# The second attention and the second expert layer of a two-layer block in one interleaved program

### What does this kernel compute?

```python
def _L1_attn_ref(x, Wv, bv, Wo, bo):          # 16 heads of 8, q = k = v
    p = (jnp.einsum('bsd,ed->bse', x, Wv) + bv).reshape(b, s, h, dk).transpose(0, 2, 1, 3)
    scores = jnp.einsum('bhqd,bhkd->bhqk', p, p) / math.sqrt(dk)
    out = jnp.einsum('bhqk,bhkd->bhqd', jax.nn.softmax(scores, axis=-1), p)
    return jnp.einsum('bsd,ed->bse', out.reshape(b, s, h * dk), Wo) + bo
...
def _L1_ffn_ref(x, gate_w, gate_b, w0, b0, w1, b1, w2, b2):   # 8 experts, top 2
    top_v, top_i = jax.lax.top_k(xt @ gate_w.T + gate_b, TOP_K)
    h0 = jnp.einsum('td,ehd->eth', xt, w0) + b0[:, None, :]
    h1 = jnp.einsum('td,ehd->eth', xt, w1) + b1[:, None, :]
    out_all = jnp.einsum('eth,edh->etd', h0 * jax.nn.silu(h1), w2) + b2[:, None, :]
    ...
    out = (softmax(top_v)[:, :, None] * sel).sum(axis=1)
...
x = x + _L0_attn_ref(xn, ...) + _L0_ffn_ref(xn, ...)
xn = _layernorm(x, axis=-1)
x = x + _L1_attn_ref(xn, ...) + _L1_ffn_ref(xn, ...)     # x: 4 x 1024 x 128, f32
```

### Which lines change?

The expert layer's 16 units for a tile are laid into the 32 steps of two attention groups: an even step computes h1 of a unit and projects an earlier one down, an odd step computes h0. The four heads of a group lie in four strips of 32 partitions (24 rows of data, two for the maxima), so that each score product contracts over 24 or 26 rows in a strip of its own. Only PA holds the scores that wait for an exponential; PB and one bank of PC hold the raw scores whose maxima are taken, now in alternation two units in one VectorE instruction and one unit in another; the other bank of PC and one of PD belong to the expert layer. The products with V stand behind the first pair of scores of a step. The projection down is one f32 product where it was three fp32r products, with no split of its input; the gates are read back from memory on all partitions and applied on GpSimd; L and R come from copies in memory laid out in strips. In the diff PB, PC and PD are named by `bank(2)` to `bank(7)`.

Sizes and the sequence of slots:

```diff
-    LAG, LAG1 = 3, 4
-    TURN, TURN1 = LAG + 2, LAG1 + 2
-    PROJECT_AT = 11
+    LAG, LAG1 = 3, 2
+    TURN = LAG + 2
+    SUMS_AT, REC_AT, ON_AT, PROJECT_AT, TURN_OUT_AT = 3, 5, 9, 7, 11
...
-    MAXIMA = 2 * 4 * HG * (N // TB)
-    CARRY = 16
-    SLOTS, T1, T0 = MAXIMA + 2, CARRY + 3, CARRY + 36
-    PRO, PRO_T0 = MAXIMA - CARRY + 1, 38
...
+    UNITS = 4 * HG * (N // TB)
+    CYCLE = 22
+    TURN_AT = 1
+    CARRY = 8
+    SLOTS = 2 * CYCLE
+    PRO = 2 * CYCLE - CARRY - 1
     SLOTS_END = CARRY + 1
+    T1, T0, PRO_T0 = CARRY + TURN_AT, CARRY + CYCLE + TURN_AT, CYCLE - 1 + TURN_AT
...
-    MR = 3 * HG * DK
+    MR = 3 * DK
...
+        def first_unit(pos):
+            return 0 if pos == 0 else 3 * (pos // 2) + (-1 if pos % 2 == 0 else 1)
+        def unit_of(u):
+            return u // (HG * (N // TB)), u // HG % (N // TB), u % HG
...
+        def slots_of(k, kind):
+            n = SLOTS if kind == "body" else SLOTS_END
+            return range(min(SLOTS * k // 16, n), min(SLOTS * (k + 1) // 16, n))
```

SyncE, loads of L and R:

```diff
             def load_lr(g, par):
-                for r, (l, q) in enumerate(((phd, phd), (phd, pld), (pld, phd))):
-                    sp.dma_start(R[par][HG * DK * r:HG * DK * (r + 1), :].bitcast(F32),
-                                 q[bass.ds(g * 32, 32), :]).then_inc(sem["lr"], 16)
-                    for j in range(HG):
-                        rows = slice(HG * DK * r + DK * j, HG * DK * r + DK * j + DK)
-                        sp.dma_start(L[par][rows, j, :].bitcast(F32), l[bass.ds(g * 32 + j * DK, DK), :]).then_inc(sem["lr"], 16)
+                for dst, scratch in ((L, lsc), (R, rsc)):
+                    sp.dma_start(dst[par][:].bitcast(F32), scratch[bass.ds(g * HG, HG), :, :].rearrange("h r n -> (h r) n")
+                                 ).then_inc(sem["lr"], 16)
```

GpSimd, the gates:

```diff
+            def gated(n, p):
+                e = p // 2
+                pool.wait_ge(sem["ah"], nth_free(n * U1, p))
+                if p % 2 == 0:
+                    pool.wait_ge(sem[f"gh{e % GBS1}"], n * (E1 // GBS1 * 16) + 16 * (e // GBS1 + 1))
+                pool.wait_ge(sem["dn1"], nth_free(n * U1, p - 2))
+                pool.tensor_tensor(HF1[p % 2][:], AH[p % 2][:], GB1[e % GBS1][:], ALU.mult).then_inc(sem["hf1"], 1)
```

VectorE:

```diff
+                if kind == "two":
+                    nc.vector.tensor_reduce(MX[gp][:, half, u:u + 2], PB[:].rearrange("p (b k) -> p b k", k=TB),
+                                            AX.X, ALU.max).then_inc(sem["red"], 1)
                 else:
-                    e = (g + ahead) * 2 + u
-                    dve.wait_ge(sem["m_w"], e * 32 + 32)
-                    cp(MH[u][:], mb[0:HG * 4, 0:P]).then_inc(sem["mhi"], 1)
-                    dve.wait_ge(sem["mhi"], nth(e))
-                    tt(ML[u][:], mb[0:HG * 4, 0:P], MH[u][:], ALU.subtract).then_inc(sem["red"], 1)
+                    nc.vector.tensor_reduce(MX[gp][:, half, u:u + 1], bank(4), AX.X, ALU.max).then_inc(sem["red"], 1)
...
+            def activated(u0, p):
+                dve.wait_ge(sem["s1"], nth_free(u0, p))
+                dve.wait_ge(sem["hf1"], nth_free(u0, p - 2))
+                dve.wait_ge(sem["h0"], nth_free(u0, p))
+                nc.vector.scalar_tensor_tensor(
+                    out=AH[p % 2][:], in0=bank(5), scalar=COL1[:, 2 + p:3 + p], in1=S1[p % 2][:],
+                    op0=ALU.add, op1=ALU.mult).then_inc(sem["ah"], 1)
...
+            def two_groups(i, first, last):
+                for par in range(2):
+                    g = i * 2 + par
+                    kind = "body" if par == 0 or not last else "end"
+                    for k in range(16):
+                        mine = slots_of(k, kind)
+                        for idx in mine[0:1]:
+                            slot(g * SLOTS + (PRO + idx), (idx, kind), g, par)
+                        if k % 2 == 1:
+                            activated(i * U1, 8 * par + k // 2)
+                        for idx in mine[1:]:
+                            slot(g * SLOTS + (PRO + idx), (idx, kind), g, par)
```

ScalarE:

```diff
                 for pair in range(2):
                     act.wait_ge(sem["sc"], nth_free(s * 2, 2 * k + pair))
                     act.wait_ge(sem["av"], s + (k - 1 + AV0))
-                    fn(EX1[(2 * k + pair) % 4][:], (PA, PB)[pair][:], ACT.Exp, scale=SCALE).then_inc(sem["exq"], 1)
+                    fn(EX1[(2 * k + pair) % 4][:], PA[:], ACT.Exp, scale=SCALE).then_inc(sem["exq"], 1)
...
+            def silu_half(u0, p):
+                act.wait_ge(sem["h1"], nth_free(u0, p))
+                act.wait_ge(sem["ah"], nth_free(u0, p - 2))
+                fn(S1[p % 2][:], bank(5), ACT.Silu, bias=COL1[:, 2 + U1 + p:3 + U1 + p]).then_inc(sem["s1"], 1)
...
+            def two_groups(i, first, last):
+                for par in range(2):
+                    g = i * 2 + par
+                    for k in range(16):
+                        p = 8 * par + k // 2
+                        if k < 15 or par == 0 or not last:
+                            exps(g * 16, k + 1)
+                        if k % 2 == 0:
+                            silu_half(i * U1, p)
```

TensorE:

```diff
-                    pe.wait_ge(sem["m_r"], g * 32 + 16 * (half + 1))
-                pe.wait_ge(sem["exq"], nth_free(g * 32, 2 * (k - 1) + pair))
+                    pe.wait_ge(sem["m_r"], g * 64 + 32 * (half + 1))
+                pe.wait_ge(sem["exq"], nth_free(g * 32, 2 * k + pair - 1))
                 for jj in range(2):
-                    last = mm((PA, PB)[pair][:, TB * jj:TB * jj + TB], L[par][0:MR + 2 * HG, 2 * pair + jj, P * kc:P * kc + P],
-                              R[par][0:MR + 2 * HG, TB * half:TB * half + TB], start=True, stop=True)
+                    r = slice(32 * (2 * pair + jj), 32 * (2 * pair + jj) + MR + 2)
+                    last = mm(PA[:, TB * jj:TB * jj + TB], L[par][r, P * kc:P * kc + P],
+                              R[par][r, TB * half:TB * half + TB], start=True, stop=True)
                 last.then_inc(sem["sc"], 1)
...
             def pslot(x, idx, g, par):
-                kind, u, ahead = seq_of(idx)
+                kind, half, u, ahead = seq_of(idx)
                 gp = (par + ahead) % 2
-                mb = slot_bank(idx)
-                if not (idx[1] == "pro" and idx[0] < 3):
-                    pe.wait_ge(sem["red"], nth_free(x, -3))
-                if kind == "max":
-                    if u == 0:
-                        pe.wait_ge(sem["lr"], (g + ahead) * (15 * 16) + 16 * (2 * HG + 15))
-                    c, j, h = u // 8, (u % 8) // 2, u % 2
-                    mm(mb, L[gp][0:MR, j, P * c:P * c + P], R[gp][0:MR, TB * h:TB * h + TB],
-                       start=True, stop=True).then_inc(sem["mx"], 1)
-                else:
-                    pe.wait_ge(sem["neg"], nth((g + ahead) * 2 + u))
-                    tr(mb[0:HG * 4, 0:P], MN[gp][:, u, :], IDN[:]).then_inc(sem["mx"], 1)
-            def group(g, par, kind):
-                n_slots = SLOTS if kind == "body" else SLOTS_END
-                for k in range(16):
-                    mine = range(min(SLOTS * k // 16, n_slots), min(SLOTS * (k + 1) // 16, n_slots))
-                    cuts = [mine[0:1], mine[1:2], mine[2:-1], mine[max(2, len(mine) - 1):]]
-                    for part in range(4):
-                        for idx in cuts[part]:
-                            pslot(g * SLOTS + (PRO + idx), (idx, kind), g, par)
-                        if part == 2:
-                            products(g, k, par)
-                        elif part < 2 and k < 15:
-                            scores(g, k + 1, par, part)
-                        elif part < 2 and kind == "body":
-                            scores(g + 1, 0, 1 - par, part)
+                if idx[1] == "pro" and idx[0] == 1:
+                    pe.wait_ge(sem["red"], nth_free(x, -1))
+                elif not (idx[1] == "pro" and idx[0] < 3):
+                    pe.wait_ge(sem["red"], nth_free(x, -2))
+                if kind == "turn":
+                    pe.wait_ge(sem["neg"], nth((g + ahead) * 2 + half))
+                    tr(bank(4)[0:HG * 4, 0:P], MN[gp][:, half, :], IDN[:]).then_inc(sem["mx"], 1)
+                    return
+                if half == 0 and u == 0:
+                    pe.wait_ge(sem["lr"], (g + ahead) * 32 + 32)
+                for v in range(2 if kind == "two" else 1):
+                    c4, h, j = unit_of(u + v)
+                    r = slice(32 * j, 32 * j + MR)
+                    c = 4 * half + c4
+                    last = mm(bank(2 + v if kind == "two" else 4), L[gp][r, P * c:P * c + P],
+                              R[gp][r, TB * h:TB * h + TB], start=True, stop=True)
+                last.then_inc(sem["mx"], 1)
...
+            def gate_half(i, p):
+                c = slice(P * p, P * p + P)
+                tok = bass.ds(i * TB, TB)
+                pe.wait_ge(sem["ah"], nth_free(i * U1, p - 1))
```

(212 more changed lines are left out.)

290 lines of the change are left out of this document (96 added, 194 removed).

### What does the profiler show before the change?

How to read it: one execution, slowest core, us unless ns; L and a number is a source line. 1 busy time by engine, 2 the same in 40 slices (tenths; PEclk the granted TensorE clock), 3 DMA queues, 4 the chain that set the end, 5 groups by cost and what they waited for, 6 DMA issues and landing times.

```text
span 1847.5 us, 30685 instructions
## 1 busy us (share of the span) xinstructions
PE 1714.0 (93%) x8040; PEld 1094.0 (59%) x8040; DVE 1500.0 (81%) x2845; ACT 1084.1 (59%) x1458; POOL 103.3 (6%) x64
## 2 busy tenths in 40 slices
PE   4686779999999768999999999999999999999999
PEld 3554568767777464555555555555555537777776
DVE  6877689988888877788888888888888838888887
ACT  2222358877777541566666666666666675554544
POOL 0221100000000125000000000000000000000000
PEclk8888889999999866899999999999999999999999
DMA  6000179898898711000000000000000101101000
GB/s 186 9 6 9 36 150 163 173 168 173 167 173 170 167 64 46 25 31 30 30 24 30 30 29 30 30 28 22 21 25 30 30 13 26 25 24 25 18 18 18
DMA packets 89307, 114.15 MB, mean 62 GB/s; under 512 B 34768, under 2 KB 45344, under 8 KB 88880
## 3 DMA queue, kind: packets, MB, share of 16 engines
q1 hardware_dynamic: 89264, 113.65, 27.2%
HBM read 96.48 MB, written 16.52 MB: 61 GB/s over the span
## 4 chain that ended last, share of the span: by engine, by line
PE 60%; DVE 1%; issue 0%; ACT 0%; ACTq 0%
PE PD L1293 14%; PE PC L1307 11%; PE PA L1280 7%; PE PB L1280 7%; PE PD L1307 4%; PE PC L320 2%; PE PA L320 2%; PE PA L322 2%; PE PC L322 2%; PE PB L320 2%; PE PA L321 2%; PE PC L321 2%; PE PB L321 2%; PE PB L322 2%; DVE MX L853 1%; PE PD L1384 1%
## 5 line engine op out<-in xcount | busy, mean ns | idle before, releaser
L853 DVE TENSOR_REDUCE MX<-PC 128x1 f32<-128x512 f32 x704 | 459.1, 682 | 104.0 <-PE PC L1307 104.0
L1042 ACT ACTIVATE EX<-PA 128x1024 f32<-128x1024 f32 x256 | 262.0, 1023 | 283.8 <-PE PA L1280 255.4
L1307 PE MATMUL PC<-R,L 96*128 96x512 f32 x704 | 296.1, 446 | 2.7 <-ACT GTT L1034 2.0
L1293 PE MATMUL PD<-EX,VA 128*32 128x512 f32 x2048 | 273.7, 606 | 0.6 <-ACT EX L1042 0.6
L1042 ACT ACTIVATE EX<-PB 128x1024 f32<-128x1024 f32 x256 | 260.5, 1018 | 0.2 <-PE PB L1280 0.2
L1307 PEld LDWEIGHTS PC<-R,L 96*128 96x128 f32 x704 | 128.4, 193 | 181.5 <-DVE MX L853 163.0
L853 DVE TENSOR_REDUCE MX<-PD 128x1 f32<-128x512 f32 x320 | 217.7, 680 | 19.1 <-PE PD L1307 19.1
L755 DVE TENSOR_TENSOR HF<-SU,GB 128x512 f32<-128x512 f32 x256 | 176.9, 691 | 48.8 <-DMA GB<-gd 27.5
L992 ACT ACTIVATE HH<-HF 128x512 fp32r<-128x512 f32 (+1 forms) x264 | 165.2, 626 | 31.2 <-DVE HF L755 28.1
L735 DVE TENSOR_TENSOR HL<-HF,HH 128x512 fp32r<-128x512 f32 (+1 forms) x264 | 180.4, 684 | 1.0 <-ACT HH L992 0.2
L1082 ACT ACTIVATE S<-PA,COL 128x512 f32<-128x512 f32 x128 | 88.1, 688 | 150.6 <-PE PA L322 150.6
(11 more groups left out here) (250 smaller groups left out, 2691.6 us busy)
## 6 DMA issues: line engine op xcount, KB each, us to landing
GB<-gd SPq DMA_DIRECT2D x512, 128.0 KB, 6.2
od<-OSB SPq DMA_DIRECT2D x32, 256.0 KB, 2.0
R<-phd SPq DMA_DIRECT2D x32, 128.0 KB
L<-phd SPq DMA_DIRECT2D x128, 32.0 KB
WUL_RAW<-in_w_up SPq DMA_DIRECT2D x1, 2080.0 KB, 10.4
X<-in_x SPq DMA_DIRECT2D x4, 512.0 KB, 7.2
W1R<-in_w SPq DMA_DIRECT2D x2, 1024.0 KB, 6.0
phd<-PH SPq DMA_DIRECT2D x4, 512.0 KB, 2.7
```

Source lines behind the costliest of these rows:

```text
L853: nc.vector.tensor_reduce(MX[gp][:, half, j, c4, h:h + 1], mb, AX.X, ALU.max).then_inc(sem["red"], 1)
L1042: fn(EX1[(2 * k + pair) % 4][:], (PA, PB)[pair][:], ACT.Exp, scale=SCALE).then_inc(sem["exq"], 1)
L1293: last = mm(bank(7)[32 * j:32 * j + 32, :], VA[par][:, kc, j, :], EX1[(2 * k + j // 2) % 4][:, TB * (j % 2):TB * (j % 2) + TB], start=(kc ...
L1307: mm(mb, L[gp][0:MR, j, P * c:P * c + P], R[gp][0:MR, TB * h:TB * h + TB], start=True, stop=True).then_inc(sem["mx"], 1)
```

### What were the times without the change?

| what | value |
|---|---|
| time, median of 3 runs | 1862.73 us |
| time of the profiled execution | 1849.35 us |
| its span | 1847.5 us |
| PE busy | 1714.0 us (93%) |
| DVE (VectorE) busy | 1500.0 us (81%) |
| ACT (ScalarE) busy | 1084.1 us (59%) |
| POOL (GpSimd) busy | 103.3 us (6%) |
| PE on the chain that ended last | 60% of the span |
| mean granted TensorE clock | 0.951 of full speed |

### What happened to the run time?

The kernel now needs 22.9% more time.

The changed kernel takes 2294.9 us (median of 4 runs, 2278.89 to 2327.66); the kernel before, in runs beside it, 1863.39 us (1860.74 to 1864.94). The ratio is 1.2289, 95% interval 1.2189 to 1.2389: 23% slower. The ratio leaves out the run of 2327.66 us, over 1.5% above the fastest, and is therefore not 2294.9 / 1863.39. The profiled execution has a span of 2281.3 us and a mean granted TensorE clock of 0.772, where the kernel before has 0.951.

A forecast was written before the change was run, and what follows sets the result against it. TensorE was taken to bound: 3.5 us a step, with 0.25 added to the 3.1 us chain through PA, 3.75; 256 steps take 960 us. 1863 - 1101 + 960 + 15 gave 1737, predicted as 1735 us, 1665 to 1810.

The forecast's parts named there:

- its sum for a step: Interleaved step, TensorE: scores 0.56, products with V 1.1, maxima 0.7, three fp32r products 0.7, projection 0.5, given as 3.5 us.
- this chain: PA alone carries the scores: per pair 0.42 us scores, 0.1 handover, 1.02 exponential, a closed chain of 3.1 us a step.
- 0.28 us for such a pair: Score products on TensorE: two strips of rows assumed to run side by side, an estimated 0.28 us a pair.
- The forecast's way to a slower kernel: Two strips of rows run one after the other: 0.18 us more for 3.4 pairs, 4.35 us a step, about 1890 us.
- the 0.25 us added for lateness: Interleaved step: TensorE comes late to parts of the closed chain through PA, so 0.25 us is added, giving 3.75 us.
- the forecast of 3.75: Interleaved stage: 3.75 us a step, 960 us for 256 steps, in place of 1,101 us for attention and experts together.
- 15 us were forecast for the end: End of kernel: heads and output of the last tile, formerly hidden, add some 15 us of loads and stores.
- the 652 records it counted: Attention before: 652 records of pair A's scores, four a step, in 500 us: 163 steps of 3.07 us each.
- an estimated 1.2: VectorE in the interleaved stage: a reduction of two units takes 1.2 us; VectorE, at 3.0 us a step, does not bound.

### Why was the prediction wrong?

**The main cause: alternating Silu and Exp on ScalarE.** The interleaving puts one Silu of the expert layer between the exponentials of every second attention step. ScalarE then loads its tables twice per two steps, 255 times 1.283 us. With Identity in place of Silu, and all else as changed, the loads are gone and the kernel takes 1829.6 us (0.9877 of the kernel before, measured beside it) instead of 2294.9 (1.2289). By these ratios, times the 1863.4 us of the kernel before, that is 449 us of difference, more than the whole loss of 427 us. The forecast of 1735 us (1665 to 1810, faster at 0.90) was wrong in direction because its sum for a step listed TensorE, VectorE and the two exponentials, and put the Silu (0.69 us) and the loads at nothing, without a reason. The profile of the kernel before has a load of 1.28 us at the line of that very Silu:

```profile
L1082 ACT ACT_TABLE_LOAD x1 | 1.3, 1283 | 0.0
```

There it comes once, at the start of the expert layer, since that layer holds no exponential.

The Trainium skill, page "ScalarE: Activation LUTs", section "What ACT_TABLE_LOAD costs", gives 1283 ns for a load, the same for every set, and a drain of 1380 ns beside it; its rules for kernel authors say to do all of one set before switching. The 1283 ns agree with the trace. A drain of that size does not show: Silu starts 0.01 us behind the end of its load (1522.54 + 1.28 to 1523.83), and the load 0.02 us behind the end of the exponential before it (1521.49 + 1.03 to 1522.54).

**Loads cost more than their own time, in two ways.** First, they lie open. One PSUM tensor carries all scores, so scores, exponential and next scores form a closed chain; while ScalarE loads, TensorE cannot write ahead and later waits 1.22 us. A load also starts only when the scores that its exponential waits for are there (start us, duration us, engine, line, operation, and in brackets the idle time before it and what ended it):

```profile
1514.90 1.28 ACT L1078 ACT_TABLE_LOAD   x1 [2.04 <-PE PA L1321]
```

ScalarE had been idle for 2.04 us before this one. The forecast saw this chain (scores, exponential, next scores: 3.1 us a step) and named it as a danger, but closed it without the loads. In the kernel before, with two tensors for the scores, the same number of loads forced by a one-column Silu cost only 90 us (1942.3 against 1852.7), and ScalarE was busy 99% of the attention; in the changed kernel it is busy 64% of the stage (914 of 1420 us) and waits for scores in most of the rest. That the single tensor makes this difference is read from the traces; no run changed it alone, and nothing waited for the one-column Silu either.

**Second, TensorE's clock falls.** In the stage the granted clock is 0.72 on average: it goes back and forth between the two levels, 1.2 and 2.4 GHz (0.50 from 1510 to 1515 us, 0.99 from 1516 to 1536, 0.78 from 1537 to 1560). Two runs show that this follows from the waits. Without loads it is 1.00. With all loads kept and four matmuls without use in every odd step, placed in the wait, it is 1.00 too, and the kernel takes 2025.5 us (1.0881 of the kernel before): 262 us faster by doing more. So 449 us split into at least 262 us of clock and at most 187 us of loads in the chain; what the four matmuls cost lies in the second part. The forecast took every TensorE duration from stretches at clock 1.00 and gave no chance to another. The page "TensorE: Matmul & The Clock Gate" of the Trainium skill (Part 1) says the gate follows how busy the array has been lately; the two runs agree.

**Strips of rows were under-priced.** The score products lie in strips of 32 partitions so that two of them run side by side, and the forecast took 0.28 us for such a pair. Measured in the run with Identity: about 0.43 us where a full-height product follows, less where strips follow (the scores start 0.09 us behind a pair of the maxima's products, in the median from 1000 to 1500 us). The order of the program, products with V right behind the first pair of scores and the gate or value half behind the second, makes both pairs pay about that (0.42 and 0.40 us on average). Moving one slot of maxima (raw scores for VectorE to reduce, in strips too) next to the scores took 41 us off (0.9877 to 0.9655 of the kernel before). The forecast's way to a slower kernel, that two strips run one after the other (4.35 us a step), did not come: a pair took 0.50 us, as one product does.

The trace of the run with Identity shows where its step of 4.10 us goes, by the distances between the starts of TensorE's instructions from 1000 to 1500 us: scores 0.88 us a step (forecast 0.56), products with V 1.08 (1.1), slots of maxima 0.61 (0.7), three fp32r products 0.88 (0.7), projection down 0.56 (0.5), the rest 0.08 (none). TensorE is idle for 0.10 us of it, and the chain that ended last passes through no exponential there. So it is TensorE's own work that fills this step, and not the chain through PA with the 0.25 us added for lateness; the forecast's terms, which add to 3.56 us and not 3.5, were short by 0.54 us, 0.32 of it for scores. Over the whole stage (first scores at 759.9 us, last at 1797.5) a step takes 4.06 us: 256 x 0.31 = 79 us more than the forecast of 3.75. The rest of the kernel takes 41 us more than before, where 15 us were forecast for the end; its stage begins at 759.9 us, where the kernel before begins its attention at 743.8. That makes 1842 us of the forecast's 1737, beside 0.9877 x 1863.4 = 1840 us measured.

**What was right.** Both stages did become one, and without the loads the interleaved kernel is 1.2% faster than before, with the moved slot 3.5%. Both times stand with Identity in the place of Silu; no run reaches them with the function that the reference has. The forecast called the 652 records it counted those of one pair of scores; they are of both, and at four a step its 3.07 us hold. VectorE did not bound (0.71 of the stage even without loads), and a reduction over two units took 1.22 us against an estimated 1.2.

### What carries over to other kernels?

Before two stages are interleaved, list the functions of ScalarE in each: if they alternate where they did not before, count a table load (1.28 us here) for each change, in the chain and not in the average. Then ask what a new short, regular wait of TensorE does to its clock; a stage with PE at 93% busy can hide it, since matmuls at half clock count as busy for longer (615 ns for a score product, 485 in the run with Identity), and the granted clock is the row to read first. Products in strips of rows did better here when they stood one behind the other, away from full-height ones.

### What did the runs show of the hardware?

- Matmuls added into a short wait paid for themselves: 512 fp32r matmuls more, 262 us less. Short waits, up to 1.2 us in the steps shown, went with a mean granted clock of 0.72; with that wait filled it was 1.00.
- Two products in different strips of rows start together, and a further strip pair 0.11 us later in the stretch shown (0.27 us in the median behind a single strip product); a full-height product behind them starts at 0.43 us. At half clock the distance to the full-height product is 0.72 us in the chain of the changed kernel.
- A table load starts within 0.03 us of the exponential's end when nothing else is awaited, but one that belongs to an exponential stands behind that exponential's wait. In the changed kernel 88 us of idle time before such loads were waits for scores. Whether a load ordered ahead of that wait would hide in it was not tried.
